# Moving the first half's output turns and give-backs from the second half's experts to the second half's picks

### What does this kernel compute?

```python
k = int(EXPERT_CAP * t / NUM_EXPERTS)            # 2 * 256 / 8 = 64 tokens for each expert and batch
probs = jnp.transpose(softmax(x @ gate_w), (0, 2, 1))
g, m = jax.lax.top_k(probs, k)
xin = jax.vmap(lambda xb, mb: xb[mb])(x, m)      # the picked tokens
h = jax.nn.gelu(jnp.einsum('nekd,edf->nekf', xin, w1))
h = jnp.einsum('nekf,efd->nekd', h, w2)
weighted = g[..., None] * h
out = zeros.at[flat_idx].add(weighted)           # given back to the tokens they came from
x = x + jnp.tanh(g_ffn[1]) * out.astype(jnp.bfloat16)
```

### Which lines change?

In the pick stage of the second half, batch by batch, the first half's outputs are now turned, copied, given back and added to x; the experts of the second half run without them. The first half uses PSUM banks 2 and 3 for this, the banks of the experts' outputs, and not 0 and 1, which the picks use. PE waits for the first half's last kept output before the picks, and for the last of the eight copies out of bank 3 (`d_o`) before the experts. On DVE `gate_slots(b + 1)` and `add_outputs(b)` follow each `mark(HB + b + 2)`; on PE `turn_outputs(i - 2)` follows `turn`, and `give_back(i - 2)` follows `pick_tokens`; on ACT `slots_down(i - 2)` stands between `select` and `take`. No arithmetic is added or left out.

```diff
--- before.py
+++ after.py
@@ -715,7 +715,7 @@
                 act.wait_ge(s["d_ty"], b + 1)
                 if b >= 2:
                     act.wait_ge(s["d_out0"], b - 1)
-                act.activation(y_slots[:, b % 2, :, :], bank[0][:, :].rearrange("p (k d) -> p k d", k=FC), ACT.Copy)\
+                act.activation(y_slots[:, b % 2, :, :], bank[2 if b < HB else 0][:, :].rearrange("p (k d) -> p k d", k=FC), ACT.Copy)\
                     .then_inc(s["d_ys"], 1)
 
             def picks(half):
@@ -725,8 +725,13 @@
                 take(half, 0)
                 for i in range(2, HB):
                     select(b0 + i, i % 2)
+                    if half:
+                        slots_down(i - 2)
                     take(half, i - 1)
                 take(half, HB - 1)
+                if half:
+                    slots_down(HB - 2)
+                    slots_down(HB - 1)
 
             picks(0)
             experts(0, 0)
@@ -736,11 +741,8 @@
                         hidden_half(0, e + 1, i)
                     beside(4 * e + i)
             picks(1)
-            experts(1, 0)
             for e in range(E):
-                if e + 1 < E:
-                    experts(1, e + 1)
-                slots_down(e)
+                experts(1, e)
             for b in range(HB, B):
                 slots_down(b)
 
@@ -1143,7 +1145,7 @@
                 if b > 0:
                     pe.wait_ge(s["d_ys"], b)
                 for k in range(FC):
-                    ins = pe.transpose(bank[0][:, k * P:(k + 1) * P], yt[b // HB][:, b % HB, 2 * k:2 * k + 2, :], ident[:, :])
+                    ins = pe.transpose(bank[2 if b < HB else 0][:, k * P:(k + 1) * P], yt[b // HB][:, b % HB, 2 * k:2 * k + 2, :], ident[:, :])
                 ins.then_inc(s["d_ty"], 1)
 
             def give_back(b):
@@ -1154,7 +1156,7 @@
                     pe.wait_ge(s["d_o"], b)
                 for j in range(TPB):
                     for k in range(FC):
-                        ins = mm(bank[1][:, j * D:(j + 1) * D], gated[:, b % 2, k, j * P:(j + 1) * P], y_slots[:, b % 2, k, :],
+                        ins = mm(bank[3 if b < HB else 1][:, j * D:(j + 1) * D], gated[:, b % 2, k, j * P:(j + 1) * P], y_slots[:, b % 2, k, :],
                                  start=(k == 0), stop=(k == FC - 1))
                 ins.then_inc(s["d_out0"], 1)
 
@@ -1165,8 +1167,16 @@
                 pick_tokens(b0, 0, free=half > 0)
                 for i in range(2, HB):
                     turn(b0 + i, i % 2)
+                    if half:
+                        turn_outputs(i - 2)
                     pick_tokens(b0 + i - 1, (i - 1) % 2)
+                    if half:
+                        give_back(i - 2)
                 pick_tokens(b0 + HB - 1, 1)
+                if half:
+                    for i in (HB - 2, HB - 1):
+                        turn_outputs(i)
+                        give_back(i)
 
             def beside(k):
 
@@ -1209,17 +1219,17 @@
                     elif i >= 2:
                         down_half(0, e, i - 2)
                     beside(4 * e + i)
+            pe.wait_ge(s["d_yt"], E)
             picks(1)
 
             pe.wait_ge(s["d_xge"], B)
-            pe.wait_ge(s["d_yt"], E)
+            pe.wait_ge(s["d_ys"], HB)
+            pe.wait_ge(s["d_o"], HB)
             d_up(1, 0)
             for e in range(E):
                 if e + 1 < E:
                     d_up(1, e + 1)
-                turn_outputs(e)
                 d_down(1, e)
-                give_back(e)
             pe.wait_ge(s["d_yt"], 2 * E)
             turn_outputs(HB)
             for b in range(HB, B):
@@ -1613,7 +1623,7 @@
                 dve.wait_ge(s["d_out0"], b + 1)
                 if b > 0:
                     dve.wait_ge(s["d_out"], b)
-                ch.link(dve.tensor_copy(o16[:, :, :], bank[1][:, 0:N].rearrange("p (t d) -> p t d", t=TPB)))
+                ch.link(dve.tensor_copy(o16[:, :, :], bank[3 if b < HB else 1][:, 0:N].rearrange("p (t d) -> p t d", t=TPB)))
                 dve.sem_inc(s["d_o"], 1)
                 xs = x[:, TPB * b:TPB * b + TPB, :]
                 dve.scalar_tensor_tensor(xs, o16[:, :, :], tg[:, 3:4], xs, ALU.mult, ALU.add).then_inc(s["d_out"], 1)
@@ -1654,13 +1664,20 @@
                 for i in range(4):
                     beside(4 * e + i)
                 keep_outputs(0, e)
-            for b in range(HB, B):
-                mark(b, b % 2)
+            mark(HB, 0)
+            mark(HB + 1, 1)
             gate_slots(0)
+            for b in range(HB - 2):
+                mark(HB + b + 2, b % 2)
+                gate_slots(b + 1)
+                add_outputs(b)
+            gate_slots(HB - 1)
+            add_outputs(HB - 2)
+            add_outputs(HB - 1)
             for e in range(E):
-                gate_slots(e + 1)
                 keep_outputs(1, e)
-                add_outputs(e)
+                if e == 0:
+                    gate_slots(HB)
             for b in range(HB, B):
                 if b + 1 < B:
                     gate_slots(b + 1)
```

### What does the profiler show before the change?

One profiled execution on the slowest core, in us unless ns is written; L12 is line 12 of the kernel. 1 busy time (PEld: TensorE's weight loads), 2 busy tenths in 40 slices (PEclk: granted clock), 3 DMA queues, 4 the chain that ended last, 5 costly groups with the idle time before them and its releaser, 6 DMA issues.

```text
span 677.9 us, 10515 instructions
## 1 busy us (share of the span) xinstructions
PE 535.0 (79%) x3644; PEld 385.2 (57%) x3644; DVE 392.8 (58%) x1083; ACT 237.4 (35%) x422; POOL 241.0 (36%) x295
## 2 busy tenths in 40 slices
PE   4168884668779899999999955055998967999997
PEld 2024442534458799999998945032564523455576
DVE  5937886578767434345776375885044179223366
ACT  0035563135412333333333333033663416433311
POOL 2599966037600772005744077204002204000000
PEclk9559997579966999999999985567999979999999
DMA  7940000001193787768886211000000000000011
GB/s 214 299 144 1 2 1 1 0 24 51 53 332 118 239 263 234 217 201 254 252 262 192 79 48 54 24 0 1 1 0 0 1 0 1 1 15 16 16 32 47
DMA packets 60809, 62.61 MB, mean 92 GB/s; under 512 B 6242, under 2 KB 52322, under 8 KB 60514
## 3 DMA queue, kind: packets, MB, share of 16 engines
q1 hardware_dynamic: 56674, 53.71, 25.6%
q0 software_dynamic: 4096, 8.40, 3.7%
HBM read 43.74 MB, written 18.35 MB: 92 GB/s over the span
## 4 chain that ended last, share of the span: by engine, by line
PE 68%; DVE 23%; issue 3%; ACT 3%; DMA 1%; SPq 1%; POOL 0%; DVEq 0%; ACTq 0%
PE bank L959 11%; PE big L949 11%; PE bank L1136 8%; PE big L1121 7%; PE low L1157 4%; PE big L819 3%; PE bank L838 2%; DVE area_w L1585 2%; PE bank L842 2%; PE low L795 2%; PE bank L910 2%; PE bank L849 2%; DVE x L1479 2%; PE low L767 2%; PE low L939 1%
## 5 line engine op out<-in xcount | busy, mean ns | idle before, releaser
L1381 DVE SCALAR_TENSOR_TENSOR area_h<-area_h,big 128x1024 f32<-128x1024 f32 x46 | 56.1, 1220 | 72.4 <-ACT area_h L601 71.8
L959 PE MATMUL bank<-area_w,area_h 128*128 128x128 f32 x736 | 91.6, 278 | 1.8 <-DVE area_h L1381 1.8
L451 POOL DMA_INDIRECT slots_in<-area_z,pos x64 | 61.5, 961 | 81.7 <-DVE pos L1447 62.8
L949 PE MATMUL big<-area_w 128*128 128x256 f32 x368 | 90.3, 390 | 0.0
L959 PEld LDWEIGHTS bank<-area_w,area_h 128*128 128x128 f32 x736 | 87.5, 195 | 2.2 <-DVE area_h L1381 1.2
L601 ACT ACTIVATE area_h<-big 128x1024 f32<-128x1024 f32 x46 | 47.1, 1024 | 116.6 <-PE big L949 113.2
L949 PEld LDWEIGHTS big<-area_w 128*128 128x128 f32 x368 | 68.9, 197 | 8.0
L1136 PE MATMUL bank<-area_h,w_down 128*128 128x512 f32 x128 | 61.4, 621 | 0.0
L685 ACT ACTIVATE area_h<-big 128x512 f32<-128x512 f32 x64 | 38.0, 597 | 61.0 <-PE big L1121 61.0
L484 POOL DMA_INDIRECT area_k<-slots_out,pos x32 | 30.4, 950 | 58.5 <-DMA slots_out<-area_w 44.6
L1333 DVE TENSOR_REDUCE neg_max<-low 128x16 bf16<-128x1024 f32 x32 | 39.1, 1221 | 15.6 <-PE low L795 15.6
(11 more groups left out here) (240 smaller groups left out, 972.1 us busy)
## 6 DMA issues: line engine op xcount, KB each, us to landing
area_w<-in_w SPq DMA_DIRECT2D x46, 512.0 KB, 3.8
slots_in<-zero_e SPq DMA_DIRECT2D x2, 2944.0 KB, 15.2
area_w<-slots_in SPq DMA_DIRECT2D x46, 128.0 KB, 3.6
slots_out<-area_w SPq DMA_DIRECT2D x46, 128.0 KB
x<-in_x SPq DMA_DIRECT2D x8, 256.0 KB, 5.0
w_up<-in_w_up SPq DMA_DIRECT2D x1, 2048.0 KB, 10.7
w_down<-in_w_down SPq DMA_DIRECT2D x1, 2048.0 KB, 13.9
out<-x SPq DMA_DIRECT2D x16, 128.0 KB, 1.8
```

The lines of the kernel that those rows point to most:

```text
L451: pool.indirect_dma_start(out=slots_in[g], out_offset=bass.IndirectOffsetOnAxis(ap=pos[:, k, t:t + 1], axis=0), in_=z_all[:, t, :], in_off ...
L949: ins = mm(big[u][:, f * SW:(f + 1) * SW], wb[:, r, f * P:(f + 1) * P], xt[:, u, :], start=True, stop=True)
L959: ins = mm(bank[2 + u][:, t * D:(t + 1) * D], hid0[:, u, f, t * P:(t + 1) * P], wb[:, r, F + f * D:F + (f + 1) * D], start=(f == 0), stop= ...
L1381: dve.scalar_tensor_tensor(hid0[:, u, :, :], hid0[:, u, :, :], 1.0, big[u][:, :].rearrange("p (f n) -> p f n", f=FC), ALU.add, ALU.mult).t ...
```

### What were the times without the change?

| what | us |
|---|---|
| median of 3 runs (681.2 to 683.3) | 681.85 |
| the profiled execution | 679.66 |
| its span | 677.9 |
| first `mark` of the second half (DVE L1585) starts | 561.16 |
| the second half's third `mark` starts | 564.73 |
| first `d_up` of the second half (PE L1121) starts | 579.12 |
| last `d_down` (PE L1136) leaves the chain of waits | 650.33 |
| first `turn_outputs` of the second half (PE L1146) starts | 651.96 |

### What did the forecast say?

The prediction took a closed DVE, PE and ACT loop of 6.6 us a batch to set the pick stage: experts start 33.7 us later, less 16.9 saved beside them, 16.8 us more; 698.5 us, range 694 to 703.

### What happened to the run time?

The kernel now needs 2.4% more time.

| what | before | after |
|---|---|---|
| median, us | 681.53 (4 runs, 679.79 to 683.3) | 697.08 (4 runs, 696.7 to 699.22) |
| the profiled execution, us | 679.66 | 699.22 |
| its span, us | 677.9 | 697.4 |
| second half's first `mark` to its first `d_up`, us | 561.16 to 579.12: 17.96 | 560.94 to 615.49: 54.55 |
| from there to the first `turn_outputs` of the second half (chain of waits), us | 579.12 to 652.12: 73.0 | 615.49 to 671.45: 55.96 |

The changed kernel is slower: ratio 1.0242, 95% interval 1.0213 to 1.0271. The profiled execution of the changed kernel is its slowest run, and that of before, 679.66 us, lies a little under all four of its runs, so the two spans differ by 19.5 us where the medians differ by 15.55.

A forecast was written before the change was run, and what follows sets the result against it.

The forecast's parts named there:

- this loop, its order and its price: Second half's pick stage: DVE's add waits for PE's give-back, behind the turn of DVE's latest mark; about 6.6 us a batch.
- DVE's 4.2 us a batch: Second half's pick stage: DVE's own mark, gate and add, 4.2 us in all, fit into the 6.6 us loop.
- The prediction's rival: Pick stage: engines overlap until only DVE's work counts; experts start 15.8 us later, time 681 us; within 0.3%: chance 0.04.
- 17.8 us taken from a saturated PE: Second half's experts: removing eight pairs of output turns and give-back, 2.22 us each, shortens the stage by 17.8 us.
- 0.9 us at the end: End of the second half's experts: about 0.9 us returns, as nothing on PE hides the last kept output's copy.
- 6.6 us an iteration: Second half's pick stage: mark, select, output copy, add, give-back and handovers make about 6.6 us a batch.
- 51.6 us for the whole pick stage: Second half's pick stage: two marks and a gate, six loops of 6.6 us, then about 7.1 us; 561.2 to 612.8.
- The step that missed: PE's clock: Pick-stage loop: PE gaps of about 2.3 us should not lower its clock, as gaps up to 2 us left 1.00.
- 16.8 us more: Whole kernel: experts start 33.7 us later, less 16.9 us saved beside them, makes 16.8 us more.

### Why was the prediction right, and where it missed?

- **The main cause.** The changed kernel is slower, 697.08 against 681.53 us, because the change made a closed loop out of three engines' lists. DVE's list has the add of batch b ahead of the mark of the next batch; the add waits for PE's give-back; the give-back stands in PE's list behind the turn of the mark just made, and needs a copy that ACT's list has behind the select of the same turn. An iteration took 6.49 us at the full clock where the old picks took 1.83 us a batch. With the same work and only DVE's add moved behind the next mark, the iteration took 4.10 us, the kernel 684.66 us, and the loss against the kernel before fell from 2.42% to 0.72%. With the output turn and its copy put ahead of the turn and select, so that less of the work stood in the loop, the iteration took 5.48 us and the loss was 1.50%. The prediction forecast this loop, its order and its price.
- **The Trainium skill on the order.** The Trainium skill, "PSUM — Partial Sum Buffer", section "Engine vs sequencer instructions", says that the queues of ScalarE, VectorE and GpSimdE are strict FIFO. The trace agrees: DVE waited 2.42 us for a give-back while the mark that PE was to wait for stood behind the add in its list.
- **It was not the amount of work.** The prediction held that DVE's 4.2 us a batch would fit into the loop. They did: with every gate of the loop computed twice, 1.37 us more for each, the iteration took 6.54 us, DVE's wait shrank from 2.42 to 1.17 us, and the kernel took 698.23 us, which can't be told from 697.08. The prediction's rival, in which only DVE's work counts, put the experts' start 15.8 us later; its own terms (33.5 us after 561.2, against 579.1) give 15.6.
- **The saving beside the experts.** Forecast were 17.8 us taken from a saturated PE, less 0.9 us at the end; measured were 17.0 us (73.0 to 55.96). PE had nothing between its stretches, an up and a down of 3.43 us each for every expert, and the last kept output, 0.70 us, stood bare.
- **The size of the loop.** Forecast were 6.6 us an iteration and 51.6 us for the whole pick stage (561.2 to 612.8). At the full clock the iteration took 6.49 us, and with short work for PE put into its gap, in an execution whose clock was 1.00 throughout, the stage took 50.8 us. That is 32.8 us more than the 17.96 of before, and less 17.0 this is 15.8; the medians differ by 15.55.
- **The step that missed: PE's clock.** The prediction said that gaps of PE of about 2.3 us would leave the clock at 1.00, as gaps of up to 2 us in the old picks had. In the profiled execution three of the six iterations ran partly at the lower level and took 8.1, 7.52 and 7.50 us, 3.7 us in all above 6.49; its pick stage was 54.55 us. The old picks were thin ground for this step: only one of their gaps was near 2 us, as the trace of before shows, and those ahead of the turns from 565.99 on were 0.30 to 0.34 us.

```profile
562.35 0.62 PE L1096 MATMUL low<-ident,area_w 128*128 128x128 f16 x8 [1.91 <-DVE area_w L1585]
...
564.17 0.61 PE L1096 MATMUL low<-ident,area_w 128*128 128x128 f16 x8 [1.21 <-DVE area_w L1585]
```

- **How much of the nearness was luck.** The forecast was 16.8 us more and the medians differ by 15.55, though a term was left out that was 3.7 us in the one execution traced. The other three runs of the changed kernel, 696.7 to 697.4 us, were shorter than the traced 699.22, and their granted clock over the whole kernel was 0.887 to 0.892 against 0.880; what it was in their pick stages no trace shows. With the short work in PE's gap the kernel took 695.66 us, ratio 1.0235 (1.0197 to 1.0273) against 1.0242 (1.0213 to 1.0271): the clock is at most a small part of the loss in the median.
- **What is left.** With the add one mark later the kernel is still 0.72% slower than before, 684.66 against 680.09 us. The trace shows a pick stage of 40.6 us, 22.6 us more than the old one, against 17.0 us saved beside the experts; the stage began 1.15 us earlier in that trace. Its iteration of 4.10 us is, by the trace, a chain of PE and ACT, turn, select, copy and a give-back of 2.05 us, in which PE is nearly full: 22.78 of the 25 us from 572 to 597 us. No run shortens that chain, so that it sets the 4.10 us is read and not shown by an experiment. The first iteration ran mostly at the lower clock (0.59 from 565 to 572 us) and took 5.83 us.

### What carries over to other kernels?

Before work is moved beside another stage, write each engine's list for one iteration and follow every wait once around: if the circle passes through the same iteration's work on all engines, the price is the sum of its links and not the busiest engine's share. An idle engine is no free room as long as a consumer stands in its list ahead of the next producer; put the consumer one iteration later, as the add moved behind the next mark brought 6.49 down to 4.10 us here. Also, work taken from a saturated stage gains only if the receiving stage grows by less than the other shrinks: even with the loop cut, 17.0 us were saved and 22.6 us paid.

### What did the runs show of the hardware that was not expected?

The granted clock of PE changed between iterations that hold the same work. The busy times of the changed kernel, cut finer (columns as above):

```profile
567.00:572.00 5.00, 4.97 (x25) 4.00 (x26) 1.89 (x6) 2.11 (x3) 1.35 (x2) 0.53 0.00 0
572.00:575.00 3.00, 0.96 (x9) 0.77 (x7) 1.84 (x6) 0.00 (x0) 0.00 (x0) 1.00 0.00 1
575.00:578.50 3.50, 3.33 (x16) 2.42 (x17) 2.04 (x7) 1.51 (x2) 1.35 (x2) 0.51 0.13 37
578.50:582.00 3.50, 1.98 (x17) 1.75 (x15) 1.33 (x4) 0.60 (x1) 0.00 (x0) 1.00 0.00 0
582.00:595.00 13.00, 7.96 (x64) 6.10 (x64) 7.78 (x25) 4.00 (x6) 2.70 (x4) 1.00 0.08 22
595.00:599.00 4.00, 3.33 (x16) 2.41 (x17) 2.53 (x9) 1.51 (x2) 0.00 (x0) 0.57 0.11 33
```

The shares of 0.51 to 0.57 are nearly the lower level, 1.2 GHz, and 1.00 is the upper, 2.4 GHz; a turn of 0.62 us took 1.03 us at the lower. Gaps of 2.21 us stood before the turns at 575.17, 582.69, 589.18 and 595.67, and the first and last of these ran at the lower level and the two between at the upper, so the length of a gap alone does not tell which level follows. The same work also ran at either level in different executions. In the kernel with twelve turns of the identity (1.47 us) behind each give-back of the loop but its last, the clock was 1.00 from 561 to 571 us, before the first of these turns at 571.24; the changed kernel, with the same list on PE up to there, had 0.53 from 567 to 572. With every gate computed twice and nothing put into the gaps, four iterations with gaps of 2.27 to 2.28 us ran at 1.00 from 572 to 600 us. So what lowered the clock stays open, and that work in the gaps keeps it up is not shown. The Trainium skill, "TensorE: Matmul & The Clock Gate", section "Part 1: The HAM clock gate (the "warmup" mystery)", says that the chip sets the clock between half and full by how busy PE has been recently. The two levels in the trace agree with it; no run here shows why the clock fell in one execution where it stayed up in another.
